# A graph layer with a mixture of experts: sixteen tiles instead of four dispatched before the first scatter of results

## What was changed

The number of tiles of the second half that GpSimd dispatches before it waits for the first turn's output goes from 4 to `CHUNK_ENDS[4][2] - CHUNK_ENDS[3][1]`, which is 41 - 25 = 16. After that it still dispatches one tile in each turn until none is left: in turns 1 to 8, where it was turns 1 to 20. All waits and all transfers stay as they are.

```diff
             t = HALVES[1][0]
             for n in range(TOTAL):
-                ahead = 4 if n == 0 else 1
+                ahead = CHUNK_ENDS[4][2] - CHUNK_ENDS[3][1] if n == 0 else 1
                 for _ in range(ahead):
                     if t < TILES:
                         if t in [a for _, a, _ in CHUNK_ENDS]:
```

## The computation

```python
probs = softmax(tokens @ router_w.T)
rw, re = top_k(probs, 2);  rw = rw / rw.sum(-1)
combine = zeros((N, 8)).at[arange(N)[:, None], re].set(rw)
out = tokens
for e in range(8):
    h = gelu(tokens @ w1[e] + b1[e])
    out = out + combine[:, e:e + 1] * (h @ w2[e] + b2[e])
```

## The kernel as it stood

| what | value |
|---|---|
| median of 3 runs | 2397.88 us (2397.08 to 2398.15) |
| the profiled execution, its own time | 2401.15 us |
| its span in the profile | 2399.4 us |
| TensorE busy | 2203.9 us (92%) |
| GpSimd busy | 468.9 us (20%) |
| scatters of outputs on GpSimd (L1511) | 114, mean 981 ns; idle before them 145.3 us |
| start to start of indirect DMAs issued back to back on GpSimd | 1.27 us (0.96 us and 0.30 us between) |
| loads of a turn's rows (`rows<-dispatched`) | 114, median 2.4 us to landing |

### Profiler output for the unedited kernel

One profiled execution on the slowest core, in us unless ns is written; L12 is line 12 of the kernel. 1 busy time (PEld: TensorE's weight loads), 2 busy tenths in 40 slices (PEclk: granted clock), 3 DMA queues, 4 the chain that ended last, 5 costly groups with the idle time before them and its releaser, 6 DMA issues. The chain is left out here.

```text
span 2399.4 us, 64993 instructions
## 1 busy us (share of the span) xinstructions
PE 2203.9 (92%) x26460; PEld 1979.6 (83%) x26460; DVE 1959.4 (82%) x3210; ACT 1060.1 (44%) x2204; POOL 468.9 (20%) x421
## 2 busy tenths in 40 slices
PE   6999989999999999999999999999999965697972
PEld 3556678999999999999989999999989965697972
DVE  8776568999999999999999999999999767543545
ACT  4754414444444444444444444444444345354441
POOL 7261010111111111111100111111100016376331
PEclk9999999999999999999999999999999965699996
DMA  6112220111111111111111111111114023354445
GB/s 166 10 30 95 105 78 5 50 50 50 50 50 50 50 50 49 44 38 33 37 48 49 50 50 50 50 50 50 50 46 117 2 67 113 97 170 158 157 155 206
DMA packets 122111, 169.31 MB, mean 71 GB/s; under 512 B 10350, under 2 KB 97924, under 8 KB 121820
## 3 DMA queue, kind: packets, MB, share of 16 engines
q1 hardware_dynamic: 106044, 129.10, 18.7%
q0 software_dynamic: 15776, 36.02, 5.1%
HBM read 62.17 MB, written 102.90 MB: 69 GB/s over the span
## 5 line engine op out<-in xcount | busy, mean ns | idle before, releaser
L1038 PE MATMUL bank<-feat,a_high 128*128 128x256 f32 x4900 | 836.8, 293 | 1.2 <-DVE a_low L869 1.0
L1038 PEld LDWEIGHTS bank<-feat,a_high 128*128 128x128 f32 x4900 | 668.9, 191 | 6.2 <-issue 1.6
L869 DVE TENSOR_TENSOR a_low<-bank,a_high 128x512 fp32r<-128x512 f32 x625 | 423.2, 677 | 99.1 <-ACT a_high L966 99.0
L1038 PE MATMUL bank<-feat,a_low 128*128 128x256 f32 x2450 | 491.4, 282 | 0.0
L966 ACT CAST a_high<-bank 128x512 fp32r<-128x512 f32 x625 | 364.9, 588 | 240.2 <-PE bank L1025 214.8
L878 DVE TENSOR_TENSOR acc<-acc,bank 128x512 f32<-128x512 f32 x625 | 418.8, 670 | 13.9 <-PE bank L1038 1.1
L1013 PE MATMUL bank<-hot_hi,hot_lo 64*64 64x98 f32 x12800 | 362.6, 250 | 21.3 <-DVE hot_hi L860 17.9
L1038 PEld LDWEIGHTS bank<-feat,a_low 128*128 128x128 f32 x2450 | 377.4, 190 | 0.0
L860 DVE TENSOR_TENSOR hot_hi<-hot_a,hot_b 128x1664 f32<-128x1664 bf16 x200 | 377.2, 1886 | 0.0
L1013 PEld LDWEIGHTS bank<-hot_hi,hot_lo 64*64 64x64 f32 x12800 | 286.0, 132 | 77.6 <-issue 29.6
L958 ACT COPY a_more<-bank 128x392 f32<-128x392 f32 x416 | 182.1, 490 | 335.8 <-PE bank L1013 335.8
(11 more groups left out here) (256 smaller groups left out, 2532.2 us busy)
## 6 DMA issues: line engine op xcount, KB each, us to landing
dispatched<-blank SPq DMA_DIRECT2D x26, 2080.0 KB, 12.6
rows<-dispatched SPq DMA_DIRECT2D x114, 130.0 KB, 2.4
feat<-feat_rows SPq DMA_DIRECT2D x25, 512.0 KB, 4.5
feat_rows<-feat_out SPq DMA_DIRECT2D x24, 512.0 KB, 2.8
later_rows<-results SPq DMA_DIRECT2D x18, 640.0 KB, 6.2
out<-acc SPq DMA_DIRECT2D x9, 640.0 KB
acc<-in_x SPq DMA_DIRECT2D x2, 2048.0 KB, 19.1
later_rows<-in_w SPq DMA_DIRECT2D x16, 256.0 KB, 4.4
```

The costliest lines, as they stand in the source:

```text
L869: nc.vector.tensor_tensor(a_low[:, slot, :, 0:w, :].rearrange("p u t (e l) -> p (t e) u l", e=2), ab[slot][:, 0:w * 2 * P].rearrange("p (h ...
L1038: last = nc.tensor.matmul(ob[slot][:, t * D:(t + 1) * D], a[:, slot, u, t, :], feat[:, s, u, h, :], start=m == 0, stop=m == len(products) - 1)
```

## A guess before measuring

In the expert phase TensorE was taken to set the pace at about 4.2 us a turn, with GpSimd lagging at 5.07 us. Removing the stall before turn 26 gave 2397.9 - 5.5 = 2392.4 us, range 2390.6 to 2395.8.

## Timing with the edit

Run time stayed within half a per cent, down by 0.15%.

| | before | after |
|---|---|---|
| median of 18 runs each | 2397.66 us (2394.69 to 2399.32) | 2394.27 us (2387.0 to 2397.15) |
| ratio, 95% interval | | 0.9985 (0.9978 to 0.9992) |
| the profiled execution, its own time | 2401.15 us | 2394.62 us |
| its span in the profile | 2399.4 us | 2392.9 us |

The change saves 3.4 us; by the interval, 1.9 to 5.3 us.

A forecast was written before the change was run, and what follows sets the result against it.

The forecast's parts named there:

- the 24 moved issues fit into GpSimd's idle time: Before GpSimd's first scatter: 24 issues, 30.4 us, fit into 33.08 us of idleness, ending near 2081.3, before the scatter's 2083.96.
- the next stall stays and only comes sooner: First load of results still waits for turn 28's scatter, which already followed its output at once; it comes 5.5 us sooner.
- the stall costs 5.5 us: Between the outputs of turns 25 and 26: 9.70 us apart against 4.20 us unstalled, so removal saves 5.5 us.
- the gain is above 0.2%: Whole kernel: the forecast gain is barely over 0.2% (4.8 us); chances 0.62 faster, 0.31 within, 0.07 slower.
- The way to slower: First turns: 24 early writes crowd row loads, causing an equal stall, while a later wait swallows the gain; 2403.4 us, slower 0.07.

## Afterwards

### Why the prediction held, and where its price is open

- **The cause.** The time fell because the last dispatch of the second half no longer lands after the turns (each takes two blocks of rows through both layers of their experts) have come to need it. SyncE may load turn 29's rows only when all 24 tiles of that half are in DRAM; before, GpSimd issued the last one at 2184.13 us, four issues a turn at 5.07 us against TensorE's 4.19 us, and TensorE stood still for these rows for 3.74 us. After, it is issued at 2125.70 us, and turns 25 and 26 follow each other in 4.19 us instead of 9.70 us. Three runs show it. With only the last tile held back until turn 24, and the scatters on time, the stall came back (7.52 us between the outputs): it isn't the lag of the scatters. That kernel's time, 0.9991 (0.9978 to 1.0004) of the kernel before, doesn't say by itself how much of the gain was lost. With two tiles ahead instead of four the last dispatch came 10 us later against the turns, the gap grew to 20.06 us, and the kernel took 11 us longer (1.0046, 1.0031 to 1.0062). With eight ahead the stall was gone as with sixteen (4.18 us), and the time was 0.9968 (0.9957 to 0.9980) and, measured again, 0.9981 (0.9970 to 0.9993).
- **That the 24 moved issues fit into GpSimd's idle time** was right: they ended 3.84 us before the first scatter could start, and none of them waited for its places.
- **That the next stall stays and only comes sooner** was right: GpSimd's lag had already been worked off by turn 28, and the outputs of turns 29 and 30 are 14.49 us apart, where they were 14.79. Counted from the first output, turn 30's comes 5.8 us sooner.
- **That the stall costs 5.5 us "the restart at the lower clock included"** is the step that was priced from too little. It took as fixed what one execution showed. In that execution TensorE idled 3.74 us, and its granted clock then fell to 0.50; in the run with the last tile held back it idled 3.11 us, kept 2.4 GHz, and the stall cost 3.33 us. The two stalls differ by 0.63 us of waiting and 1.55 us of clock. An estimate from these: with its own wait but without the fall, the stall before would have cost 5.51 - 1.55 = 3.96 us. How often the clock falls in the kernel before isn't known, as it was profiled once; and the two executions differ in their idle time, so they don't show that the fall is a matter of chance. The Trainium skill, "TensorE: Matmul & The Clock Gate", in its part on the HAM clock gate, says of the clock's rise that the point of the transition varies from run to run. The rise ahead of the first turns agrees (3.9 and 5.4 us after the first product in two executions with eight tiles ahead); of the fall in this stall no run shows it.
- **A cost that the prediction didn't have:** sixteen tiles' dispatches run beside VectorE's table of turns, and two instructions there take 0.38 and 0.37 us instead of 0.17 and 0.19 us (0.36 to 0.41 us in all three executions with sixteen ahead). In all three both end 0.01 to 0.04 us before the GpSimd issue beside them ends, while others of their shapes beside issues keep 0.17 and 0.19 us. The stretch before the first low part is 15.7 us in three executions with sixteen ahead and 15.25 us in four with fewer: 0.4 us back. The Trainium skill, "GPSIMD Engine Reference", section Key points, says that GpSimd shares its SBUF interfaces with VectorE, and that the contention is with VectorE instructions in a 2-port perf mode or with two SBUF inputs. Here the two-input ones of 0.64 us stayed at 0.64 us, and the trace doesn't give the mode of the two that grew: no run shows that it was this interface.
- **The sum.** 3.3 to 5.5 us less 0.4 us is 2.9 to 5.1 us. Measured were 3.4 us (1.9 to 5.3, from 0.9985) and, timed again beside the kernel before, 5.0 us (2.9 to 7.2, from 0.9979). The forecast of 2392.4 us was 1.9 us low; the measured 2394.27 us lies inside its range. The forecast gain of 5.5 us lies just outside the first interval and inside the second, so the times don't settle whether it was too large. Nor do they settle whether the gain is above 0.2%, to which the prediction gave 0.62: 0.15% and 0.21% were measured.
- **The way to slower**, early writes crowding the loads of the first turns' rows, didn't come about: all turns from 0 to 25 are 4.19 us apart after as before.

The 6.5 us between the two profiles is not the gain either. 3.23 us of it lie behind turn 30, where TensorE waits for loads of rows (18.1 us before, 17.3 us after) and VectorE for loads of results (16.2 and 16.5 us). That stretch took 174.71 us before and 171.48 us after, and 167.6 to 171.4 us in the profiles of the five other runs, with no order by the number of tiles ahead. What makes the difference there isn't shown.

### What to carry to other kernels

When one queue serves both a stream that another stage will need whole and a stream that is needed only much later, ask which of its items is waited for last, and let that stream go first while the engine is idle; eight tiles ahead were enough here, and sixteen bought nothing more that the times could show. A stall read from one trace is a sample: before pricing its removal, split it into the wait and the restart at the lower clock, which came here with an idle time of 3.74 us and not with one of 3.11 us. And compare two profiles stretch by stretch: here half of the difference in span lay behind turn 30, where nothing shows an effect of the change.

### What the runs showed of the hardware

TensorE's granted clock fell to 0.50 some 0.6 us after it resumed work from 3.74 us of idleness in one execution (for some 3 us, worth 1.55 us), and stayed at 1.00 behind 3.11 us of idleness in another. Ahead of the first turns the clock rose from 0.50 to 1.00 between 3.1 and 5.6 us after the first layer-1 product in seven executions, and the first output came 10.07 to 11.20 us after that product, in the same order; two executions of one kernel had the rise at 3.9 and 5.4 us. Beside indirect DMA issues on GpSimd, two one-input VectorE instructions of 0.17 and 0.19 us took 0.36 to 0.41 us, in all three executions where issues ran beside them, each time ending 0.01 to 0.04 us before the issue did. Other one-input instructions of the same shapes beside issues stayed at 0.17 and 0.19 us, and the 0.64 us instructions on 128x464 elements at 0.64 us.
